# Latents and heads per group of four sequences, and matmuls without a reader in TensorE's waits

**Profile.** One profiled execution on the slowest core, in us unless ns is written; L12 is line 12 of the kernel. 1 busy time (PEld: TensorE's weight loads), 2 busy tenths in 40 slices (PEclk: granted clock), 3 DMA queues, 4 the chain that ended last, 5 costly groups with the idle time before them and its releaser, 6 DMA issues.

```text
span 266.9 us, 7029 instructions
## 1 busy us (share of the span) xinstructions
PE 213.5 (80%) x2670; PEld 165.9 (62%) x2670; DVE 157.1 (59%) x360; ACT 130.1 (49%) x301; POOL 105.5 (40%) x284
## 2 busy tenths in 40 slices
PE   3869966999899799899989978888857624999880
PEld 2758855877778678687777867766746412545440
DVE  6470575087547769669668678466562453466550
ACT  0245437274737657567576586754646061233220
POOL 5750266125725573573573672352351000211100
PEclk9986996599679999999999999966965865799997
DMA  6970020007100010010000000000000020012211
GB/s 220 362 264 0 4 80 4 2 14 292 38 15 2 0 39 5 4 27 20 0 22 22 2 17 25 4 18 24 2 20 27 18 44 1 9 65 72 71 66 61
DMA packets 10318, 13.24 MB, mean 50 GB/s; under 512 B 1902, under 2 KB 8494, under 8 KB 10158
## 3 DMA queue, kind: packets, MB, share of 16 engines
q1 hardware_dynamic: 9086, 11.36, 13.2%
q10 hardware_dynamic: 1200, 1.44, 1.7%
HBM read 8.28 MB, written 2.26 MB: 39 GB/s over the span
## 4 chain that ended last, share of the span: by engine, by line
PE 61%; DVE 17%; ACT 8%; issue 6%; DMA 2%; POOL 1%; SPq 1%; DVEq 1%; ACTq 0%
PE ps L642 8%; PE ps L865 7%; PE ps L749 7%; PE ps L612 7%; PE ps L691 7%; DVE mx L961 5%; PE ps L852 5%; ACT prob L481 5%; DVE dif L969 5%; PE ps L684 3%; PE ps L660 3%; PE ps L663 3%; DMA xin<-in_patches 2%; PE ps L722 2%; PE ps L774 2%
## 5 line engine op out<-in xcount | busy, mean ns | idle before, releaser
L368 POOL TENSOR_TENSOR dif<-dif,rc 128x512 f32<-128x512 f32 x32 | 32.9, 1049 | 58.5 <-DVE rc L995 58.5
L481 ACT COPY prob<-ps 64x512 f32<-64x512 f32 x64 | 37.5, 585 | 28.8 <-PE ps L722 27.6
L961 DVE TENSOR_REDUCE mx<-ps 128x16 f32<-128x1024 f32 x16 | 19.6, 1224 | 40.4 <-PE ps L691 40.4
L612 PE MATMUL ps<-wt,xin 128*128 128x256 f32 x108 | 26.6, 401 | 5.1 <-DMA wt<-in_wtok 4.3
L722 PE MATMUL ps<-ident,dif 128*128 128x128 f32 x128 | 21.9, 297 | 6.7 <-ACT prob L481 6.6
L612 PEld LDWEIGHTS ps<-wt,xin 128*128 128x128 f32 x108 | 21.1, 202 | 8.4 <-DMA wt<-in_wtok 4.3
L406 POOL COPY wsel<-wall 128x129 f32 x16 | 5.6, 351 | 49.1 <-DVE gate L1144 22.3
L506 ACT ACTIVATE dif<-dif 128x1024 f32<-128x1024 f32 x16 | 16.9, 1057 | 14.8 <-DVE dif L969 14.8
L749 PE MATMUL ps<-prob,vz 69*32 69x69 f32 x1024 | 23.3, 255 | 0.8 <-ACT prob L490 0.8
L594 ACT ACTIVATE hid<-ps,wsel 64x69 f32<-64x69 f32 x32 | 10.1, 314 | 27.9 <-PE ps L852 27.8
L993 DVE TENSOR_REDUCE total<-dif 128x16 f32<-128x1024 f32 x16 | 19.5, 1217 | 5.7 <-ACT dif L506 5.7
(11 more groups left out here) (169 smaller groups left out, 432.1 us busy)
## 6 DMA issues: line engine op xcount, KB each, us to landing
xin<-in_patches SPq DMA_DIRECT2D x8, 384.0 KB, 5.6
out_rows<-res SPq DMA_DIRECT2D x8, 276.0 KB
res<-h SPq DMA_DIRECT2D x64, 32.0 KB
wall<-in_experts SPq DMA_DIRECT2D x1, 1540.0 KB, 9.0
h<-in_txt SPq DMA_DIRECT2D x7, 128.0 KB, 4.7
wt<-in_wtok ACTq DMA_DIRECT2D x3, 256.0 KB, 3.7
xin<-in_patches SPq DMA_DIRECT2D x3, 128.0 KB, 4.0
posb<-in_pos_rows SPq DMA_DIRECT2D x1, 256.0 KB, 5.2
```

The lines of the kernel that those rows point to most:

```text
L368: pool.tensor_tensor(at, at, by.unsqueeze(3).to_broadcast([P, HQ, 2, QM]), ALU.mult).then_inc(norm_done, 1)
L481: act.copy(prob[0:QM, b % PS, f * HH:(f + 1) * HH, 0:QM], ps[f * QM:(f + 1) * QM, 4, :].rearrange("p (h q) -> p h q", q=QM)).then_inc(prob ...
L612: last = nc.tensor.matmul(ps[:, bank, 0:C], xin[:, n % XS, k, :], wt[:, k, :], start=(k == 0), stop=(k == KX - 1))
L961: nc.vector.tensor_reduce(mx[:, :].rearrange("p (r c) -> p r c", r=HQ), ps[:, 0:HQ, 0:4 * QM].rearrange("p r (c k) -> p r c k", k=QM), AX_ ...
```

**Starting point.**

| | before |
|---|---|
| time, median of 3 runs | 272.43 us (270.61 to 273.88) |
| the profiled execution's own time | 269.41 us |
| its span | 266.9 us |
| busy: TensorE, VectorE, ScalarE, GpSimd | 80%, 59%, 49%, 40% |
| chain that ended last: TensorE, VectorE, ScalarE | 61%, 17%, 8% |
| TensorE's granted clock over the span | 0.879 |
| the same, 66.7 to 80.0 us, and 200.0 to 206.0 us | 0.74, 0.50 |
| scores of passes 1, 2, 3, 4 begin at | 38.00, 52.12, 62.44, 75.91 us |
| scores of passes 5, 6, 7, 8 begin at | 86.65, 97.07, 107.71, 118.13 us |
| scores of passes 13, 14, 15 begin at | 168.75, 180.58, 188.89 us |

**Reference program.**

```python
x = layernorm(h)
q = x @ wq_lat @ wq_heads            # 256 -> 64 -> 256, keys and values likewise
k = x @ wk_lat @ wk_heads
v = x @ wv_lat @ wv_heads
att = softmax(where(causal, q @ k.T * SCALE, -inf))   # per head
h = h + (att @ v) @ w_proj + b_proj
z = layernorm(h) * ln_g + ln_b
probs = softmax(batch_norm(mean(z, tokens)) @ Wr + br)
idx, gate = argmax(probs), max(probs)
h = h + gate * (relu(z @ W_down[idx] + b_down[idx]) @ W_up[idx] + b_up[idx])
```

**Modification.** Latents are made for a group of four sequences at once, where they were made for a pair: queries and keys share one product (64 columns of weights each, 276 tokens), and the values of the group's two pairs go to the two halves of the partitions with a 64-column product each. The heads of queries and keys are made for the whole group in even passes (into banks 0 to 3), those of the values in odd passes (into banks 0 and 1). Each copy out of PSUM (`latents_out`, `queries_out`, `values_out`, `keys_out`) runs once for a group on twice the columns. The weights are stacked anew on the host: `w_lat_qk` has queries and keys side by side, `w_heads_v` stands twice.

Beside this, `fill` puts in matmuls of 256 columns whose result nobody reads: in passes 0 and 1, in the passes from 13 on, in the drain, and at three places in and behind the router.

```diff
-            def latents(j, bank=5):
-                pe.wait_ge(xT_done, j // 2 + 2)
...
-                for m, w in ((0, wlqv), (1, wlk)):
-                    for k in range(KC):
-                        last = nc.tensor.matmul(ps[:, bank, m * PN:(m + 1) * PN], w[:, k, :],
-                                                xT[:, k, j * PN:(j + 1) * PN], start=(k == 0), stop=(k == KC - 1))
+            def latents(g):
+                pe.wait_ge(xT_done, g + 2)
+                if g > 0:
+                    pe.wait_ge(lat_cp, g)
+                for k in range(KC):
+                    nc.tensor.matmul(ps[:, 5, 0:GN], wlqk[:, k, :], xT[:, k, g * GN:(g + 1) * GN], start=(k == 0),
+                                     stop=(k == KC - 1))
+                for k in range(KC):
+                    for p in range(2):
+                        last = nc.tensor.matmul(ps[p * LAT:(p + 1) * LAT, 5, GN:GN + PN], wlv[:, k, :],
+                                                xT[:, k, (2 * g + p) * PN:(2 * g + p + 1) * PN], start=(k == 0),
+                                                stop=(k == KC - 1), tile_position=(0, p * LAT),
+                                                skip_group_check=True)
                 last.then_inc(lat_mm, 1)
 
-            def heads(j):
...
-                query(0)
-                value(0)
-                query(1).then_inc(q_mm, 1)
-                value(1).then_inc(v_mm, 1)
-                key(0)
-                key(1).then_inc(k_mm, 1)
+            def queries_keys(g):
+                pe.wait_ge(lat_cp, g + 1)
+                if g == 0:
+                    pe.wait_ge(h_added, 3)
+                else:
+                    pe.wait_ge(sub_done, 2 * g - 1)
+                for f in range(KC):
+                    q = nc.tensor.matmul(ps[:, f, 0:GN], whq[:, f * P:(f + 1) * P], lat[0:LAT, 0:GN], start=True,
+                                         stop=True)
+                    k = nc.tensor.matmul(ps[:, 2 + f, 0:GN], whk[LAT:P, f * P:(f + 1) * P], lat[LAT:P, 0:GN],
+                                         start=True, stop=True)
+                q.then_inc(q_mm, 1)
+                k.then_inc(k_mm, 1)
+
+            def values(g):
...
+                    pe.wait_ge(sub_done, 2 * g)
+                for s in range(2):
+                    for p in range(2):
+                        rows = slice(p * LAT, (p + 1) * LAT)
+                        last = nc.tensor.matmul(ps[0:T, p, s * C:(s + 1) * C],
+                                                lat[rows, GN + s * T:GN + (s + 1) * T], whv[rows, :], start=True,
+                                                stop=True)
+                last.then_inc(v_mm, 1)
...
             def scores(i):
-                pe.wait_ge(q_cp, min(i + 2, NPAIR))
-                pe.wait_ge(k_cp, min(i + 2, NPAIR))
-                pe.wait_ge(v_cp, min(i + 2, NPAIR))
+                pe.wait_ge(q_cp, min(i // 2 + i % 2 + 1, NG))
+                pe.wait_ge(k_cp, min(i // 2 + i % 2 + 1, NG))
+                pe.wait_ge(v_cp, i // 2 + 1)
...
+            def fill(n, bank):
+
+                for _ in range(n):
+                    nc.tensor.matmul(ps[:, bank, 0:C], ident[:, :], wt[:, 0, :], start=True, stop=True,
+                                     skip_group_check=True)
+
...
             latents(0)
-            latents(1, 7)
-            heads(0)
+            queries_keys(0)
             transpose_inputs(2)
-            heads(1)
-            latents(2)
+            values(0)
+            latents(1)
...
                         transpose_inputs(g + 3)
+                if i == 0:
+                    fill(4, 6)
+                if i == 1:
+                    fill(3, 6)
+                if i == NPAIR - 3:
+                    pe.wait_ge(lat_cp, NG)
+                if i >= NPAIR - 3:
+                    fill(4 if i % 2 else 2, 5)
                 if i % 2 == 1:
                     transpose_left(g)
-                if i + 2 < NPAIR:
-                    heads(i + 2)
+                if i < NPAIR and g + 1 < NG:
+                    (queries_keys, values)[i % 2](g + 1)
                 if i % 2 == 0 and g >= 2:
                     transpose_z(g - 2)
                 if i > 0:
                     weighted_values(i - 1)
-                if i + 3 < NPAIR:
-                    latents(i + 3)
-
+                if i % 2 == 1 and g + 2 < NG:
+                    latents(g + 2)
+
+            fill(2, 5)
             project(NG - 1)
...
+            pe.wait_ge(sub_done, NPAIR)
+            fill(7, 1)
             transpose_z(NG - 1)
...
+            fill(6, 1)
             pe.wait_ge(r_dve, 1)
...
+            fill(4, 1)
             pe.wait_ge(r_dve, 9)
...
+            fill(4, 1)
             pe.wait_ge(zT_cp, KC * (NG + 2))
             pe.wait_ge(r_dve, 10)
```

More of the change, by code:

```diff
@@ L63, with early_fusion @@
 WPK = WDN + C
-def early_fusion(nc, patches, wtok, txt, pos_rows, tok_b, cls_tok, pos_cls, w_lat_qv, w_lat_k, w_heads_q,
+def early_fusion(nc, patches, wtok, txt, pos_rows, tok_b, cls_tok, pos_cls, w_lat_qk, w_lat_v, w_heads_q,
                  w_heads_k, w_heads_v, w_proj, b_proj, cols, w_router, b_router, experts, out):
@@ L91, in early_fusion @@
         vz = sb("vz", [T, RING, 2 * HEADS // 2, 2 * VS])
-        lat = sb("lat", [P, 2, 2 * PN])
+        lat = sb("lat", [P, GN + PN])
         wt = sb("wt", [P, KX, C])
@@ L95, in early_fusion @@
         posb = sb("posb", [P, 2, C])
-        wlqv = sb("wlqv", [P, KC, P])
-        wlk = sb("wlk", [P, KC, P])
+        wlqk = sb("wlqk", [P, KC, P])
+        wlv = sb("wlv", [P, KC, LAT])
         whq = sb("whq", [LAT, C])
-        whk = sb("whk", [LAT, C])
+        whk = sb("whk", [P, C])
         whv = sb("whv", [P, C])
@@ L352, in spread_queries @@
             def spread_queries(g):
-                pool.wait_ge(q_cp, 2 * g + 2)
+                pool.wait_ge(q_cp, g + 1)
                 cols_ = slice(g * G * QL, (g + 1) * G * QL)
@@ L422, in _ @@
             act.dma_start(h0[:, 1, :], txt[0, :, :]).then_inc(l_txt[0], 16)
-            act.dma_start(wlqv[:, :, :], w_lat_qv).then_inc(l_wattn, 16)
-            act.dma_start(wlk[:, :, :], w_lat_k).then_inc(l_wattn, 16)
+            act.dma_start(wlqk[:, :, :], w_lat_qk).then_inc(l_wattn, 16)
+            act.dma_start(wlv[:, :, :], w_lat_v).then_inc(l_wattn, 16)
             act.dma_start(whq[:, :], w_heads_q).then_inc(l_wattn, 16)
-            act.dma_start(whv[LAT:P, :], w_heads_v).then_inc(l_wattn, 16)
-            act.dma_start(whk[:, :], w_heads_k).then_inc(l_wattn, 16)
+            act.dma_start(whk[LAT:P, :], w_heads_k).then_inc(l_wattn, 16)
+            act.dma_start(whv[:, :], w_heads_v).then_inc(l_wattn, 16)
             act.wait_ge(consts, FILLED)
@@ L447, in inputs_out, with latents_out @@
                 last.then_inc(xT_done, 1)
[L449 to L457, removed]
+            def latents_out(g):
+                act.wait_ge(lat_mm, g + 1)
+                if g > 0:
+                    act.wait_ge(v_mm, g)
+                act.copy(lat[:, :], ps[:, 5, 0:GN + PN]).then_inc(lat_cp, 1)
@@ L458, in queries_out @@
+            def queries_out(g):
+                act.wait_ge(q_mm, g + 1)
+                if g == 0:
                     act.wait_ge(parity_done, 2)
-                q_in = ps[:, 0:2, 0:PN].rearrange("p f (s t) -> p f s t", t=T)
+                q_in = ps[:, 0:2, 0:GN].rearrange("p f (s t) -> p f s t", t=T)
+                slot = 2 * g % RING
+                to = qpair[:, slot:slot + 2, :, :, :, :].rearrange("p r s f h q -> p f (r s) h q")
                 for h in range(2):
-                    act.activation(qpair[:, j % RING, :, :, h, :].rearrange("p s f q -> p f s q"), q_in[:, :, :, 0:QM],
-                                   ACT.Identity, scale=parity[:, h:h + 1])
@@ L463, in queries_out, with values_out @@
-                act.activation(q_last[:, :, 2 * j * QL:2 * (j + 1) * QL].rearrange("p f (s t) -> p f s t", t=QL),
+                    act.activation(to[:, :, :, h, :], q_in[:, :, :, 0:QM], ACT.Identity, scale=parity[:, h:h + 1])
+                act.activation(q_last[:, :, g * G * QL:(g + 1) * G * QL].rearrange("p f (s t) -> p f s t", t=QL),
                                q_in[:, :, :, QM:T], ACT.Copy, scale=float(HD) ** -0.5).then_inc(q_cp, 1)
-            def values_out(j):
-                act.wait_ge(v_mm, j + 1)
-                if j == 0:
+            def values_out(g):
+                act.wait_ge(v_mm, g + 1)
+                if g == 0:
@@ L469, in values_out @@
                     act.wait_ge(vz_zero, 1)
[L470 to L473, removed]
+                if g > 1:
+                    act.wait_ge(pv_mm, 2 * (2 * g - 2))
+                slot = 2 * g % RING
+                act.copy(vz[:, slot:slot + 2, :, :].rearrange("p r n (u d) -> p (r n) u d", d=HD)[:, :, 0:4:3, :],
+                         ps[0:T, 0:2, :].rearrange("p r (n h d) -> p (r n) h d", h=2, d=HD)).then_inc(v_cp, 1)
@@ L533, in _ @@
             latents_out(0)
```

(58 more changed lines are left out.)

**Outcome.** New time over old: 0.961, so faster.

The changed kernel takes 261.14 us (median of 4 runs, 258.47 to 270.02) against 271.52 us before (269.57 to 273.88). The ratio is 0.961, 95% interval 0.948 to 0.973; it leaves out one slow run of each kernel (273.88 us before, 270.02 us after), over 1.5% above that kernel's fastest. The forecast was 256.5 us, a ratio of 0.942 to the 272.43 us known when it was made: the direction was right and the gain too large.

A forecast was written before the change was run, and what follows sets the result against it. TensorE was taken to bound the kernel, through its work per group and its stretches at 1.2 GHz. 272.4 - 5.5 - 12 - 1 + 2 gave about 256; predicted 256.5 us, 8 times in 10 between 248 and 265.

The forecast's parts named there:

- Less matmul work from regrouping: TensorE's latents and heads, made per group of two passes: 0.8 us less for each of seven groups, 5 to 6 us.
- A clock held up: Added matmuls in TensorE's waits keep its clock up in passes 1 and 13, later passes, drain and first experts: about 12 us.
- The expert loop: First experts, behind the router: lower clock loses about 2 us, to be saved by holding the clock.
- Pass 1: Pass 1 took 14.1 us where pass 5 took 10.4; 3 to 3.5 us lost to the clock, to be saved.
- the 4 us expected from passes 15, 16 and the drain: Passes 15, 16 and the drain lose about 4 us to the lower clock, to be saved by holding it.
- Pass 3: Pass 3 has no added matmuls; its clock dip may stay or move, so a third was counted, 1 us.
- Overrun: Added matmuls that run longer than the waits they fill: 2 us taken back from the gain.
- The way to the other side: Steady passes: wider gaps drop the clock once in six groups, 3.2 us each, fills overrun; about 276 us, 0.05 slower.

**Why the forecast had the direction right and the gain too large.**

The main cause of the measured gain is the granted clock from pass 13 on, held up by matmuls whose results nobody reads: the stretch from pass 13 to the end makes 5.7 of the 10.1 us between the two profiles. With these late matmuls alone, latents and heads as before, the kernel took 261.64 us beside 270.46 us for the kernel before; the whole change takes 261.14 beside 271.52. From pass 13 to the end the kernel before took 98.2 us, the changed one 92.5, the one with late matmuls alone 93.4. A kernel with the regrouping alone took 97.0, one with early matmuls alone 98.5. In the four kernels that have all the late ones, the drain and router run at a clock of 0.96 to 1.00; in the one that has them only in the drain and router, at 0.92; in the three without, at 0.67.

The forecast counted four terms.

*Less matmul work from regrouping, 5.5 us.* This term failed, in two ways. First it was mis-sized: the forecast took 0.8 us for each of seven groups, but the heads and latents of a group went from 4.36 to 3.89 us. The heads took 2.14 us, where 2.0 had been counted instead of 2.3; the latents went from 2.08 to 1.75 us. Of the 0.47 us saved, 0.43 reached the time of a steady group (21.06 to 20.63 us): the even pass lost its latents (10.42 to 9.60 us), and the odd pass got them all (10.64 to 11.03). Second, the start was left out of the sum: values wait until the queries are copied, since both use banks 0 and 1, and the next inputs are copied behind both. These are the waits of TensorE in the start of the changed kernel, 18 to 30 us (in total, times, longest):

```profile
PE ps L635 <- ACT xT L445: 2.5, 2, 1.7
PE ps L667 <- ACT q_last L464: 0.9, 1, 0.9
PE ps L652 <- ACT lat L453: 0.6, 1, 0.6
```

and these in the start of the kernel with late matmuls alone, 18 to 26.14 us, where latents and heads go by pairs:

```profile
PE ps L642 <- ACT xT L445: 0.8, 1, 0.8
PE ps L660 <- ACT vz L472: 0.6, 1, 0.6
```

That is 4.0 us of waits against 1.4, and the first scores began at 30.29 us against 26.14. Most of the other 1.5 us is the lower clock, to which the changed kernel fell at 27.2 us: its second latents took 1.68 and 1.19 us, its first 1.17 and 0.69. In the profiles the first scores began at 30.2 to 33.0 us in the four kernels with regrouping, at 26.0 to 28.4 in the four without. The gain of 0.43 us a group is some 2.4 us over passes 2 to 12; the 2.6 us of added waits in the start take that back. All matmuls without a reader, early and late, but no regrouping, took 260.84 us, the same as with it (261.14). So regrouping has no gain here that these runs can tell from nothing.

*A clock held up, 12 us.* Right in kind, and too large. With the cost of the added matmuls taken off, the forecast had counted 10 us; the stretches gave 6.57: 0.87 in passes 0 and 1, 3.17 in passes 13 and 14, 0.36 from pass 15 through the router, 2.17 in the expert loop. Passes 13 and 14 went from 20.14 to 16.97 us; the forecast had counted 3.3 us for pass 13 alone, by a window (173.4 to 186.8 us) that takes in much of pass 14, and the loss was in both. The expert loop gave 2.2 us, as counted; in the three other kernels with all the late matmuls it gave 1.0 to 1.5. Pass 1 did not come out as counted: its clock still fell, and it went only from 14.1 to 13.0 us, while the four matmuls put into pass 0 cost 1.65 us there. Of the 4 us expected from passes 15, 16 and the drain, the drain with the router gave 1.6 and the stretch from pass 15 to the last projection lost 1.2: the clock fell at 191 us all the same. The stretch took 17.1 to 18.4 us in the profiles of all eight kernels, with the added matmuls or without.

*Pass 3, 1 us.* Pass 3 went from 13.5 to 11.0 us, more than was counted, but nothing that was changed ahead of pass 13 is shown to have done it. The kernel with late matmuls alone has the same instructions up to there as the kernel before, and its pass 3 took 10.4 us. In other kernels the clock fell in pass 9 or pass 11 instead, at about 3.1 us.

*Overrun, 2 us taken back.* Somewhat more, 2.9 us. The four in pass 0 cost 1.65 us. In the drain of the changed kernel the last copy that the projection waits for was done at 198.4 us, by this line of ScalarE's timeline:

```profile
198.20 0.20 ACT L502 COPY yrest<-ps 128x20 f32<-128x20 f32 x1
```

The last projection began at 199.66, behind two added matmuls at half clock: 1.3 us.

The way to the other side, in which wider gaps make the clock fall once in each steady group, did not come about in the changed kernel's profile: passes 2 to 12 ran at 1.00.

What stays open: the median with late matmuls alone lies 8.8 us below that of the kernel before, and that of the whole change 10.4 us, while the stretch from pass 13 on shows 5 to 6 us in the profiled executions. The lowest runs agree with the profiles: 258.5 us for the changed kernel and 259.65 with late matmuls alone, against 263.89 to 265.13 for the three lowest of the kernel before, a distance of 4 to 7 us. So some 5 us is shown, and the rest is not explained. The profiles hold one hint. In the four kernels with all the late matmuls the clock first fell at 26.5 to 40.6 us and pass 3 ran at the upper level throughout; in the four others it first fell at 18.1 to 19.8 us, and pass 3 lost 1.6 to 3.1 us. No late matmul comes before these places in its execution, and there is one profile of each kernel, so whether this is chance no run here shows.

The Trainium skill, in "TensorE: Matmul & The Clock Gate", section "Part 1: The HAM clock gate (the "warmup" mystery)", says that a hardware block sets TensorE's clock to one of two levels by how busy the engine has been, and, of the rise at a kernel's start, that it comes at a different place from run to run. The traces agree: only 1.2 and 2.4 GHz and means of them are seen, the fall at 191.0 us came inside a wait of 1.38 us, and in pass 3 identical instructions saw a fall in one execution and none in another.

**What to carry to other kernels.**

Where TensorE waits for other engines and its clock falls, matmuls that nobody reads can pay. Here it mattered when they ran: seven of them at the upper clock inside a wait of 3.4 us cost nothing, while two that stood ahead of the last projection at the lower clock delayed it by 1.3 us. Before matmuls are regrouped, price the old and the new ones by rows of like shape, and follow the start of the kernel too, where the regrouped order here added 2.6 us of waits. When a kernel's time has steps of about 3 us that no edit explains, compare the stretches that an edit touches and the lowest runs, not the medians alone.

**What the runs showed of the hardware.**

Two value-latent products of 64 columns each, put beside each other in the array, ran abreast: eight records of 138 columns took 0.63 us (92.92 to 93.55), where eight of 138 columns with all 128 columns of weights took 1.04 us in the kernel before. The Trainium skill's "TensorE: Matmul & The Clock Gate", section "Part 3: Packing small matmuls — row/col tiling", says that small matmuls at different tile positions of the array run concurrently; this row agrees.

TensorE's clock fell at places that differ between executions of the same instructions, and a fall in an odd pass from 3 to 11 cost about 3.1 us in seven of eight cases (pass 9 of one kernel took 14.1 us instead of 11.0, pass 11 of another 13.5 instead of 10.4) and 1.6 us in one (pass 3 of the kernel with the regrouping alone, 12.6 instead of 11.0).
